# Projections in pairs of 64-row tiles, and the attention values moved to the end of a step

**Profile.** One profiled execution on the slowest core, in us unless ns is written; L12 is line 12 of the kernel. 1 busy time (PEld: TensorE's weight loads), 2 busy tenths in 40 slices (PEclk: granted clock), 3 DMA queues, 4 the chain that ended last, 5 costly groups with the idle time before them and its releaser, 6 DMA issues.

```text
span 1050.6 us, 16566 instructions
## 1 busy us (share of the span) xinstructions
PE 998.5 (95%) x5840; PEld 502.1 (48%) x5840; DVE 826.7 (79%) x1524; ACT 653.7 (62%) x1231; POOL 296.6 (28%) x414
## 2 busy tenths in 40 slices
PE   5899999999999999999999999999999999999893
PEld 4654444433344444454354454555444345554782
DVE  6488977899899888887998887676788996631578
ACT  3106777677777767767767767555676776566142
POOL 4123443345153433000543413020441112102600
PEclk9967999999999999999998999999999999999997
DMA  6933124122512331121512421021312110001504
GB/s 248 181 100 76 40 79 124 37 76 46 121 33 71 92 117 31 44 77 36 117 32 72 136 87 54 9 74 36 78 32 72 32 32 2 12 32 63 228 1 160
DMA packets 58146, 78.56 MB, mean 75 GB/s; under 512 B 20816, under 2 KB 39120, under 8 KB 57040
## 3 DMA queue, kind: packets, MB, share of 16 engines
q1 hardware_dynamic: 57872, 77.11, 25.7%
q10 hardware_dynamic: 192, 0.39, 0.3%
HBM read 44.97 MB, written 27.26 MB: 69 GB/s over the span
## 4 chain that ended last, share of the span: by engine, by line
PE 84%; DVE 11%; DMA 2%; issue 1%; ACT 1%; ACTq 0%; SPq 0%; DVEq 0%
PE acc L488 23%; PE scoresT L469 18%; PE scores L446 15%; DVE max_half L824 7%; PE scoresT L503 5%; PE scoresT L505 4%; PE scoresT L504 4%; PE scoresT L513 2%; PE scoresT L522 2%; PE scoresT L515 2%; PE scoresT L514 2%; PE scoresT L549 2%; PE scores L503 1%; PE scores L505 1%; PE scores L504 1%
## 5 line engine op out<-in xcount | busy, mean ns | idle before, releaser
L824 DVE TENSOR_REDUCE max_half<-scores 128x1 f32<-128x512 f32 x1024 | 645.1, 682 | 135.5 <-PE scores L446 134.6
L705 ACT ACTIVATE probs<-scoresT 128x512 f32<-128x512 f32 x1024 | 546.5, 600 | 192.6 <-PE scoresT L469 191.2
L446 PE MATMUL scores<-stack 48*128 48x512 f32 x1024 | 282.0, 439 | 15.4 <-DVE max_half L824 11.5
L488 PE MATMUL acc<-probs,v_now 128*32 128x512 f32 x2048 | 274.9, 609 | 0.0
L469 PE MATMUL scoresT<-stack 51*128 51x512 f32 x1024 | 261.0, 480 | 2.0 <-ACT probs L705 1.4
L469 PEld LDWEIGHTS scoresT<-stack 51*128 51x128 f32 x1024 | 106.5, 186 | 219.4 <-ACT probs L705 182.0
L446 PEld LDWEIGHTS scores<-stack 48*128 48x128 f32 x1024 | 138.7, 190 | 118.2 <-DVE max_half L824 106.4
L488 PEld LDWEIGHTS acc<-probs,v_now 128*32 128x32 f32 x2048 | 40.7, 108 | 78.7 <-issue 48.0
L1287 POOL TENSOR_SCALAR max_parts<-neg_max 128x16 bf16<-128x16 f32 x31 | 6.3, 203 | 241.5 <-DVE neg_max L833 223.8
L503 PE MATMUL scoresT<-f_hi,w_hi 128*128 128x512 f32 x134 | 59.6, 445 | 4.7 <-DVE f_lo L892 4.7
L1173 POOL TENSOR_SCALAR f_hi<-whole 128x512 fp32r<-128x512 f32 x36 | 22.8, 633 | 138.9 <-ACT whole L738 116.9
(11 more groups left out here) (220 smaller groups left out, 968.5 us busy)
## 6 DMA issues: line engine op xcount, KB each, us to landing
stack<-halves SPq DMA_DIRECT2D x378, 64.0 KB, 2.9
halves<-parts SPq DMA_DIRECT2D x32, 512.0 KB, 2.8
x<-in_x SPq DMA_DIRECT2D x4, 1024.0 KB, 8.0
xn<-in_x SPq DMA_DIRECT2D x3, 1024.0 KB, 6.0
x_spill<-x SPq DMA_DIRECT2D x3, 1024.0 KB, 4.3
pre_spill<-attn SPq DMA_DIRECT2D x12, 256.0 KB, 2.0
stack<-pre_spill SPq DMA_DIRECT2D x3, 1024.0 KB, 6.9
probs<-x_spill SPq DMA_DIRECT2D x12, 256.0 KB, 9.6
```

Of the source, the lines that this page charges most:

```text
L446: mm(scores[m % BANKS][:, :], q_of(slot, h)[0:STACK, kt * P:(kt + 1) * P], k_of(slot, h)[0:STACK, kh * HALF:(kh + 1) * HALF], start=True, ...
L488: one = mm(acc[j:j + 32, :], v_now[:, kt, head * VW:head * VW + 32], probs[:, step % (LAG + 1), h, qh * HALF:(qh + 1) * HALF], start=(kt = ...
L705: run(probs[:, step % (LAG + 1), h, qh * HALF:(qh + 1) * HALF], scoresT[ph.turn(m)[0]], ACT.Exp).then_inc(exp_done, 1)
L824: v.tensor_reduce(max_half[:, hp % 2, col:col + 1], scores[m % BANKS][:, :], AX.X, ALU.max).then_inc(scores_used, 1)
```

**Timings so far.**

| what | value |
|---|---|
| time, median of 3 (lowest to highest) | 1054.33 us (1051.63 to 1062.95) |
| the profiled execution: time, span | 1052.47 us, 1050.6 us |
| TensorE matmul busy | 998.5 us, 95% |
| VectorE busy | 826.7 us, 79% |
| ScalarE busy | 653.7 us, 62% |
| chain that ended last | TensorE 84%, VectorE 11%, DMA 2% |
| mean granted TensorE clock | 0.975 of full |

**Reference program.**

```python
h = _layernorm(x) * (1 + ca) + sa
Q, K, V = proj(Wq, bq), proj(Wk, bk), proj(Wv, bv)      # 16 heads of 16 features
probs = softmax(einsum('bhqd,bhkd->bhqk', Q, K) / sqrt(16))
out = einsum('bhqk,bhkd->bhqd', probs * col_scale, V)
x = x + ga * (out @ Wo.T + bo)
h = _layernorm(x) * (1 + cb) + sb
# scan over the 4 sequences: c = sigmoid(..) * c + sigmoid(..) * tanh(..)
x = x + gb * tanh(h @ wo.T + c_final @ uo.T + bo)
```

**Change tried.**

- A projection in the ring becomes two sweeps over its products. Each sweep multiplies pairs of tiles, 64 contracted rows by 256 columns, one in the upper and one in the lower half of the array's rows, into two banks; the second sweep has the halves swapped. It takes two turns of the ring.
- In such a step the order is: exponent tiles 0 and 1, first sweep, score tiles 0 and 1, exponent 2, score 2, second sweep, exponent 3, score 3, values. ScalarE and VectorE evacuate the projection ahead of their last tile.
- In every other step: exponents 0 and 1, scores 0 and 1, exponents 2 and 3, scores 2 and 3, values, fill.
- The values weighed are those of one step earlier; `probs` keeps three buffers.
- Projections of the prologue, of the tail and of the last steps without score tiles stay whole.

```diff
-LAG = 2
+LAG = 1
+PROBS = 3
+PROJECTIONS = ("qk", "v", "wo", "gate", "pre")
...
         for i in range(STEPS):
-            ring += [4 * i + n for n in range(4)]
-            if i in at and at[i] not in self.late:
-                ring.append(at[i])
+            ring += [4 * i, 4 * i + 1]
+            tiles = [4 * i + 2, 4 * i + 3]
+            if self.shares_ring(i):
+                pair = [at[i], at[i]]
+                ring += pair + tiles if self.by_halves(*at[i]) else tiles + pair
+            else:
+                ring += tiles
...
+            def project_by_halves(dst, moving, swap):
+                for n, (weights, features) in enumerate(moving):
+                    for t in range(2):
+                        g = slice(TILE * (t ^ swap), TILE * (t ^ swap) + TILE)
+                        one = mm(dst[:, t, :], weights(t)[g], features(t)[g], start=(swap, n) == (0, 0),
+                                 stop=(swap, n) == (1, len(moving) - 1))
+                return one
...
                 for i in range(STEPS):
-                    for n in range(4 if ph.in_a_row(i) else 2):
+                    has_values = prior or i >= LAG
+                    halves = ph.shares_ring(i) and ph.by_halves(*ph.at[i])
+                    for n in (0, 1):
                         exponents(ph, i, n)
+                    if halves:
+                        project(ph, *ph.at[i], swap=0)
                     if maxima_run(ph, i):
                         for n in (0, 1):
                             max_scores(ph, i, n)
-                    if prior or i >= LAG:
-                        weigh_values(ph, i)
-                    if not ph.in_a_row(i):
+                    if halves:
+                        exponents(ph, i, 2)
+                        max_scores(ph, i, 2)
+                        project(ph, *ph.at[i], swap=1)
+                        exponents(ph, i, 3)
+                        max_scores(ph, i, 3)
+                    else:
                         for n in (2, 3):
                             exponents(ph, i, n)
-                    if maxima_run(ph, i):
-                        for n in (2, 3):
-                            max_scores(ph, i, n)
-                    if i in ph.at:
+                        if maxima_run(ph, i):
+                            for n in (2, 3):
+                                max_scores(ph, i, n)
+                    if has_values:
+                        weigh_values(ph, i)
+                    if i in ph.at and not halves:
                         fill(ph, *ph.at[i])
...
+                    ahead = 3 if ph.shares_ring(i) and ph.by_halves(*ph.at[i]) else 4
                     if maxima_run(ph, i):
-                        for n in range(4):
+                        for n in range(ahead):
                             maximum(ph, i, n)
                     if i in ph.at:
                         evacuate(ph, *ph.at[i])
+                    if maxima_run(ph, i):
+                        for n in range(ahead, 4):
+                            maximum(ph, i, n)
```

More of the change, by code:

```diff
@@ L114, in __init__ @@
         self.places = [self.place(n) for n in range(len(self.plan))] if self.by_turns else []
-        late = [(name, k) for i, name, k in self.plan if i is not None and not maxima_run(self, i)]
-        self.late = late
+        self.late = [(name, k) for i, name, k in self.plan if i is not None and not maxima_run(self, i)]
+        self.at = {step: (name, k) for step, name, k in self.plan}
         self.ring = self.turn_of_banks()
         self.features = [(name, k) for _, name, k in self.plan if name in FEATURES]
-        self.at = {step: (name, k) for step, name, k in self.plan}
     def of_steps(self):
@@ L153, in turn_of_banks, with shares_ring, by_halves, second_turn @@
             return []
-        at = {i: (name, k) for i, name, k in self.plan}
+        at = self.at
         ring = []
         for i in range(STEPS):
-            ring += [4 * i + n for n in range(4)]
-            if i in at and at[i] not in self.late:
-                ring.append(at[i])
+            ring += [4 * i, 4 * i + 1]
[5 more added lines that the diff above has]
+                ring += tiles
         assert all(isinstance(user, int) for user in ring[-TURNS:])
         return ring
-    def in_a_row(self, i):
-        return i - 1 not in self.at or self.at[i - 1] in self.late
+    def shares_ring(self, i):
+        return i in self.at and self.at[i] not in self.late
+    def by_halves(self, name, k):
+        return not self.by_turns and name in PROJECTIONS and (name, k) not in self.late
     def turn(self, user):
         n = self.ring.index(user)
+        return (n - len(self.ring)) % TURNS, self.ring[n - TURNS] if n >= TURNS else None
+    def second_turn(self, user):
+        n = self.ring.index(user) + 1
         return (n - len(self.ring)) % TURNS, self.ring[n - TURNS] if n >= TURNS else None
@@ L253, in adaln_layer @@
         stack = sb("stack", [P, RING, 2, L], F32R)
-        probs = sb("probs", [P, LAG + 1, 2, L])
+        probs = sb("probs", [P, PROBS, 2, L])
         v_now = sb("v_now", [P, KT, VPITCH])
@@ L314, in adaln_layer @@
         halves = nc.dram_tensor("halves", (BATCH, 2, PIECES, D, L), F32, kind="Internal").ap()
-        scoresT = [pb(f"scoresT{i}", [P, HALF]) for i in range(TURNS)]
+        scoresT_pair = [pb(f"scoresT{i}", [P, 2, HALF]) for i in range(TURNS // 2)]
+        scoresT = [scoresT_pair[i // 2][:, i % 2, :] for i in range(TURNS)]
         scores = [pb(f"scores{i}", [P, HALF]) for i in range(BANKS)]
@@ L347, in adaln_layer @@
         pv_done = sem("pv_done")
+        first_sweep = sem("first_sweep")
         acc_used = sem("acc_used")
@@ L396, in adaln_layer @@
         before, first, mid, last, after = phases()
+        halved = [(ph.b, name, k) for ph in (first, *map(mid, range(1, BATCH - 1)), last)
+                  for _, name, k in ph.plan if ph.by_halves(name, k)]
+        sweeps = {projection: n + 1 for n, projection in enumerate(halved)}
         def q_of(slot, h):
@@ L416, in bank, with two_halves @@
                 return scores[ph.late.index((name, k)) % BANKS]
+            if ph.by_halves(name, k):
+                return scoresT_pair[ph.turn((name, k))[0] // 2][:, :, 0:D]
             return scoresT[ph.turn((name, k))[0]]
+        def two_halves(ap):
+            return ap if len(ap.shape) == 3 else by_token(ap)
         def qk_before(ph, name):
@@ L451, in take_turn @@
                 place, prior = ph.turn(user)
+                if not isinstance(user, int):
+                    place, prior = ph.second_turn(user)
                 if prior is None:
@@ L457, in take_turn @@
                     wait_read(ph, *prior)
-                return scoresT[place]
+                return scoresT[ph.turn(user)[0]]
             def exponents(ph, i, n):
@@ L488, in weigh_values @@
                         one = mm(acc[j:j + 32, :], v_now[:, kt, head * VW:head * VW + 32],
-                                 probs[:, step % (LAG + 1), h, qh * HALF:(qh + 1) * HALF],
+                                 probs[:, step % PROBS, h, qh * HALF:(qh + 1) * HALF],
                                  start=(kt == 0), stop=(kt == KT - 1))
@@ L517, in project_tokens, with feature_products @@
                 return one
+            def project_by_halves(dst, moving, swap):
[5 more added lines that the diff above has]
+                return one
+            def feature_products(et, operands):
+                rows_of = slice(et * P, (et + 1) * P)
+                for hi, lo, u in operands:
+                    for dt in range(DT):
+                        for w, f in ((w_hi, hi), (w_hi, lo), (w_lo, hi)):
+                            yield (lambda t, w=w, u=u, dt=dt: w[:, u, dt, rows_of],
+                                   lambda t, f=f, dt=dt: f[:, dt, t * D:(t + 1) * D])
@@ new lines, in token_products, with project @@
+            def token_products(u, k):
+                for dt in range(DT):
+                    for f, w in ((f_hi, w_hi), (f_hi, w_lo), (f_lo, w_hi)):
+                        yield (lambda t, f=f, dt=dt: f[:, dt, (2 * k + t) * P:(2 * k + t + 1) * P],
+                               lambda t, w=w, dt=dt: w[:, u, dt, :])
+            def project(ph, name, k, swap):
+                dst = bank(ph, name, k)
+                if swap == 0:
+                    take_turn(ph, (name, k))
+                if name == "qk":
+                    th = k % 2
+                    if swap == 0:
+                        pe.wait_ge(split_features, ph.split("hT", 2 * th + 1))
+                    half = slice(th * HALF, (th + 1) * HALF)
+                    products = feature_products(k // 4, [(f_hi[:, :, half], f_lo[:, :, half], WQ + k // 2 % 2)])
+                elif name == "gate":
+                    th, et, gate = k // 6, k // 3 % 2, k % 3
+                    half = slice(th * HALF, (th + 1) * HALF)
+                    operands = [(f_hi[:, :, half], f_lo[:, :, half], WF + gate)]
```

(40 more changed lines are left out.)

**Estimate beforehand.** TensorE, busy for 95% of the span, was taken to bound the kernel. Terms of -21, +31 and about +5 us summed to +15, taken as +11 because some waits hide in existing gaps: 1065 us, range 1025 to 1096.

**Outcome.** Change in run time: +4.9%.

The changed kernel takes 1108.61 us (median of 5, 1100.33 to 1124.25) against 1053.37 us before: 1.0491 times as long, 95% interval 1.042 to 1.0562. Ratio and interval leave out the run of 1124.25 us, which was in the slower state. The profiled execution, 1100.33 us with a span of 1098.5 us, is the fastest of the five; it lies 47.9 us above the profiled execution of the kernel before, where the medians lie 55.2 apart. The five times go with the mean granted clock of TensorE: 1100.33 us at 0.974 of full, 1107.59 at 0.970, 1108.61 at 0.963, 1124.25 at 0.949.

A forecast was written before the change was run, and what follows sets the result against it.

The forecast's parts named there:

- the other steps: Steps without a halved projection: +0.3 us in 67 transpose steps, +0.2 in 31 maxima transposes, +0.1 in 50 empty, +31 us.
- the discount: Whole kernel: some waits hide in gaps already there, so +11 us was taken instead of the sum of +15.
- TensorE as the only limit: Kernel before: TensorE bounds it, busy for 95% of the span, the chain running along it without a gap.
- TensorE's costs: On TensorE: each turn between kinds of tile costs about 0.2 us; two 64-row tiles take one 128-row matmul's time.
- 21 us less in 54 feature projections: Steps with a halved feature projection: 3.53 us instead of 3.91, in 54 steps, -21 us.
- the token projections: 35 token projections: VectorE's evacuation delays the next step's first exponent tile, +0.15 us each, about +5 us.
- The other side: Faster end: VectorE's work spread, fourth tile rarely waits, 155 other steps partly save a turn, about 1015 us; over 1% faster: 0.32.

The follow-up runs named there:

- the skipped turns: Changed kernel with the old order in steps without a halved projection, one ring turn per whole fill, turns skipped so a pair gets neighbouring banks: 1076.76 us.

**Why the prediction failed.**

**The main cause.** The profiled execution of the changed kernel took 1100.3 us, that of the one before 1052.5. In the 155 steps that have no halved projection TensorE came to wait for VectorE and ScalarE: those steps take 55.0 us more, all others together 6.9 less, 48.1 in all. (By the medians it is 1108.6 against 1053.4 us; the runs of the changed kernel differ with their granted clock, 1100.3 us at 0.974 of full and 1108.6 at 0.963.) Two loops do it. With three banks for score tiles, the fourth tile of a step waits for VectorE to reduce the first (0.69 us), and with the 1.0 us of values moved behind all tiles TensorE has nothing to do in between; that loop is 2.94 us plus the transposes behind the values. And a fill (the transposes or the unhalved projection behind the values) must be evacuated before the next step's third exponent tile, with nothing but four short tiles in between: 3.53 us with transposes of features. With the old order back in those steps, and one turn of the exponent ring (the four PSUM banks that exponent tiles and fills take in turn) for a fill instead of two, they took 457.9 us against 460.8 before, although VectorE did the same work. With half of each score tile left out of the reduction (0.42 us instead of 0.68) the changed kernel became 80 us faster and the one before 40, and the gap between them fell from 55 to 15 us.

**The step that failed: the other steps, +31 us foreseen, +55.0 measured.** The prediction priced the wait of the fourth score tile for the reduction of the first, and that wait was there. Its loop was mis-sized a little, 2.85 us for 2.94: a score tile that starts alone ahead of a turn holds the chain for 0.50 us, not 0.24, while the first tile and the gaps took 0.32 us together and not 0.50. The increments were mis-sized more: the steps with transposes of features and outputs rose by 0.4 us and not 0.3, those with a transpose of the maxima by 0.54 and not 0.2, empty ones, 59 and not 50, by 0.22 and not 0.1. What the prediction did not see at all was the second loop, through the evacuation. It hides behind the first: with the fill put ahead of the values TensorE's waits for it fell from 35 to 3, and those steps did not get shorter (522.6 us against 515.8); with the values ahead of the last two score tiles, which covers the reduction alone, the steps with feature transposes stayed at 3.51 us (3.53). Nor did it count VectorE's whole work: four reductions in a row take 2.4 to 2.5 us of a step, and where normalisations come on top the chain stays on VectorE. Why the steps with a transpose of the maxima rose most, the loop of one reduction being only 3.11 us there (2.94 and 0.17 for the transpose), is not shown; in them the chain lies on VectorE's reductions for 1.2 us of 3.3, before for 0.35 of 2.77.

**Also wrong: the discount, and TensorE as the only limit.** The terms summed to +15 us and +11 was forecast, since some waits would lie in gaps that exist; the measured difference is above the sum. And the chain before was not TensorE's alone: 7% of it were reductions, and halving them took 40 us from that kernel. In the stretch of 440 to 478 us that the prediction read as having no gap, the chain leaves TensorE at 451.30 us for 2.6 us:

```profile
451.30 0.57 issue
451.88 0.69 DVE gates L914
452.59 0.69 DVE cell_sum L917
453.28 0.61 DVE max_half L824
```

**Right: TensorE's costs.** The prediction said that a turn between kinds of tile costs 0.2 us and that two 64-row tiles go through in the time of one 128-row matmul. They do: twelve half matmuls took 0.69 us, and a halved step in mid run 3.63 us (foreseen 3.53, whole 3.91); the 0.1 is mostly the third exponent tile, which took 0.32 us on the chain. The Trainium skill, "TensorEngine Tiling (Array Packing)", section Key Properties, says that changing the tiling mode drains TensorE and that tiles work independently. The trace agrees, as far as it goes: a pair of tiles adds 0.43 us behind the values and 0.24 behind tiles of its kind.

**Half right: 21 us less in 54 feature projections.** They gave 12.2. The 32 that follow another projection gave 0.29 us each, 0.38 being foreseen; the 22 that follow a transpose gave 0.13. Missing was a new wait: the first sweep takes two turns of the ring, and behind transposes it waits for their evacuation. TensorE waited so 23 times for 9.9 us, 6.4 of them in feature projections. With the fill ahead of the values none of these waits is left, and the halved steps took 13.6 us less. The Trainium skill, "TensorEngine Tiling (Array Packing)", section Gotcha 1, says that row tiles write to different banks and so press on PSUM. A halved projection here holds two of the four banks; no run gives it one.

**Right in size, partly by luck: the token projections.** Foreseen was +5 us, since VectorE's late evacuation of v, wo and pre would hold the next step's first exponent tile; measured +5.5. The wait is there behind each of the 35, 11.4 us in all. But it is offset by what the halves save: behind another projection these steps came out 0.6 us shorter in sum, and the 12 behind a transpose 6.2 longer, 3.5 of it waits of the first sweep, which the prediction did not have.

**The other side did not come.** A faster kernel, 1015 us, needed VectorE's work to be spread so that the fourth tile rarely waits. It was not: TensorE's waits for the reductions rose from 11.5 to 47.4 us.

**What stays open.** How the 55 us divide between the order and the second turn of the ring: with the values alone put back between the tiles half came back (488.3 us), but that order also differs from the old one behind an empty step. The lag of one instead of two was not tested by itself; with the old order and the lag of one the 155 steps lost nothing. And the halves depend on the order: in the new one they win 55 us over whole projections (1163.4 to 1108.6), in the old one, with the skipped turns, the halved steps cost 25.3 us more than whole ones did and the kernel 23 (1076.8 against 1053.7). Whether the skipped turns or the two banks cost it is not shown.

**What to carry to other kernels.**

Work of the busiest engine that stands between two uses of a scarce buffer is cover: before moving it to save a turn, write down for each buffer the loop from one use to the next, through the engine that empties it, and add the pieces in the new order. Add up the emptying engine's whole work in a step as well. A turn of 0.2 us saved is lost if the loop through a 0.69 us reduction then becomes the longest. And when curing one wait moves nothing, look for a second loop of about the same length before giving up the first.

**What the runs showed of the hardware.**

- A reduction over 512 columns of PSUM took 683 ns, over 256 columns 420: by these two, 1.03 ns a column and 157 ns that don't depend on it.
- A pair of 64-row by 256-column matmuls with its two weight loads adds 0.115 to 0.12 us (0.69 to 0.71 for the twelve of a sweep), where a 128-row matmul of 256 columns adds 0.11 to 0.13 in the kernel before: the doubled number of instructions did not show.
- From 60 to 90 us TensorE was granted 0.50 of full clock, the lower level of 1.2 GHz, in the kernel before, in the changed one and with the values ahead of the last two score tiles. From 90 to 120 us the three were granted 1.00, 0.89 and 0.50. The last one's rows, with TensorE busy for 28.17 and for 30.00 of 30 us:

```profile
60.00:90.00 30.00, 28.17 (x78) 13.52 (x80) 22.71 (x43) 6.66 (x13) 1.69 (x2) 0.50 0.40 96
90.00:120.00 30.00, 30.00 (x109) 10.25 (x109) 19.90 (x41) 15.34 (x30) 10.67 (x16) 0.50 0.10 28
```

(The columns are the stretch, its us, busy us and instructions of TensorE, its weight loads, VectorE, ScalarE and GpSimd, the granted clock, the DMA share and GB/s.) One kernel's time moves with the clock it is granted: with the values ahead of the last two score tiles 1088.82 us at 0.974, 1098.59 at 0.960 and 1105.13 at 0.951. So steps that begin after 185 us, where the kernels compared were granted 0.99 to 1.00, are safer ground here than single times.
